# First loads in one queue in the order of use, and the context's normalisation and constants moved from VectorE to GpSimd

## The diff under test

The loads of `keys` and `queries` are issued by SyncE right after `first`, on the queue that carries the other loads, instead of by ScalarE on a second queue. GpSimd normalises the context in place, scales `w1c` and adds `bo` to `X`. VectorE takes the context's statistics behind the first keys and queries, and then goes to the row minima. The counts of warm matmuls at the start change.

```diff
 def load_first(sp, nc, t, s, dram):
     sp.dma_start(t["first"][:, :], dram["first"]).then_inc(s["first_loaded"], 16)
+    sp.dma_start(t["keys"][:, :], dram["keys"]).then_inc(s["keys_loaded"], 16)
+    sp.dma_start(t["queries"][:, :], dram["queries"]).then_inc(s["queries_loaded"], 16)
     sp.dma_start(t["values"][:, :], dram["values"]).then_inc(s["values_loaded"], 16)
...
 def gpsimd_program(pool, nc, t, s, dram):
...
     root_scale(pool, st, nc, t, t["cmv"][:, :, 1], t["cr1"][:, :], t["crstd"][:, :], LN_EPS, s["c_scales"])
+    for j in range(KT):
+        ins = nc.gpsimd.tensor_scalar(t["CN"][:, j, :], t["CN"][:, j, :], t["cmv"][:, j, 0:1], t["crstd"][:, j:j + 1],
+                                      ALU.subtract, ALU.mult)
+    ins.then_inc(s["cn_ready"], 1)
...
     low_parts(1)
+    pool.wait_ge(s["consts_loaded"], 16)
+    for f, c in enumerate((-1.0 / (SQ * SK), -1.0 / SQ, 1.0 / (SQ * (SK - 1.0) * (SK / 2) ** 2))):
+        nc.gpsimd.tensor_scalar(t["w1c"][:, f, :], t["w1c"][:, f, :], c, None, ALU.mult).then_inc(s["w1c_ready"], 1)
+    pool.wait_ge(s["xn_ready"], 1)
+    nc.gpsimd.tensor_tensor(t["X"][:, :, :], t["X"][:, :, :],
+                            t["boB"].rearrange("p (a d) -> p a d", a=1).to_broadcast([P, QT, D]), ALU.add).then_inc(s["bo_added"], 1)
...
     def temperature1(i):
+        pe.wait_ge(s["w1c_ready"], 3)
...
     pe.wait_ge(s["zeros_set"], 1)
-    keep_busy(nc, t, 16, 1)
+    keep_busy(nc, t, 10, 1)
     pe.wait_ge(s["first_loaded"], 16)
-    keep_busy(nc, t, 6, 1)
+    keep_busy(nc, t, 2, 1)
     pe.wait_ge(s["xn_ready"], 1)
...
     keys(0)
-    keep_busy(nc, t, 3, 1)
     queries(0)
-    keep_busy(nc, t, 6, 1)
+    keep_busy(nc, t, 7, 1)
...
         if h == GH + 2:
-            keep_busy(nc, t, 2, 6)
+            keep_busy(nc, t, 4, 6)
             temperature1(0)
...
 def attention0_scalar(act, nc, t, s, dram):
-    act.dma_start(t["keys"][:, :], dram["keys"]).then_inc(s["keys_loaded"], 16)
-    act.dma_start(t["queries"][:, :], dram["queries"]).then_inc(s["queries_loaded"], 16)
...
 def attention0_vector(dve, st, nc, t, s):
...
-    dve.wait_ge(s["values_loaded"], 16)
-    token_stats(dve, st, nc, t["CN"], t["cstats"], t["cmv"], KT, s["c_stats"])
     keys0()
     dve.wait_ge(s["bq_ready"], 1)
     queries0()
-    dve.wait_ge(s["c_stats"], 1)
-    normed(dve, nc, t, t["CN"], t["CN"], t["cmv"], t["crstd"], KT, s["c_scales"], s["cn_ready"])
-    def constants():
...
+    dve.wait_ge(s["values_loaded"], 16)
+    token_stats(dve, st, nc, t["CN"], t["cstats"], t["cmv"], KT, s["c_stats"])
...
-    constants()
     row_min(0)
...
+    dve.wait_ge(s["bo_added"], 1)
     dve.wait_ge(s["wo0_mm"], 1)
```

More of the change, by code:

```diff
@@ L323, in semaphores @@
     dve_steps pool_steps v0_set zeros_set eps_set
-    x_stats x_root x_scale xn_ready xt_mm xt_ready k_mm k_high k_ready q_mm q_high q_ready v_mm v_out bq_ready k_whole q_whole
+    x_stats x_root x_scale xn_ready w1c_ready bo_added xt_mm xt_ready k_mm k_high k_ready q_mm q_high q_ready v_mm v_out bq_ready k_whole q_whole
     c_stats c_scales cn_ready ct_mm ct_out lv_ready
```

## The program it belongs to

```python
x = x + xattn0(layernorm(x), ctx, ctx)           # the change acts here
x = x + expert_ffn0(layernorm(x))                 # 8 experts, the best one
x = x + xattn1(ctx, layernorm(x), mask)           # keys and values from layernorm(ctx) and layernorm(x)
x = x + expert_ffn1(x)                            # 8 experts, the best two, and a shared one

# xattn0, for each head
qk = Q @ K.T
scores = qk / sqrt(8)
feats = [mean(scores), mean(max(scores, -1)), mean(var(softmax(scores), ddof=1))]
t = exp(clip(w3 @ gelu(w2 @ gelu(w1 @ feats + b1) + b2) + b3))
out = softmax(qk / (2 t)) @ V                     # then @ Wo.T + bo
```

## Baseline

| what | us |
|---|---|
| median of 3 runs (191.63 to 191.71) | 191.66 |
| the profiled execution | 191.8 |
| its span on the slowest core | 190.0 |
| PE busy in it | 180.3 |
| DVE busy in it | 115.0 |
| ACT busy in it | 116.0 |
| POOL busy in it | 44.0 |

### Its profile

One profiled execution on the slowest core, in us unless ns is written; L12 is line 12 of the kernel. 1 busy time (PEld: TensorE's weight loads), 2 busy tenths in 40 slices (PEclk: granted clock), 3 DMA queues, 4 the chain that ended last, 5 costly groups with the idle time before them and its releaser, 6 DMA issues.

```text
span 190.0 us, 3233 instructions; the slowest of 8 cores (188.4 to 190.0 us)
## 1 busy us (share of the span) xinstructions
PE 180.3 (95%) x1185; PEld 119.6 (63%) x1194; DVE 115.0 (61%) x307; ACT 116.0 (61%) x218; POOL 44.0 (23%) x49
## 2 busy tenths in 40 slices
PE   7998999999999999999999999999899999989893
PEld 2433454444344555566999997688677676646892
DVE  0379999998986130157231416497857757364895
ACT  3426998586867879756544565557676566414630
POOL 4020595499921200000675230000000000000000
PEclk9999999999999999999999999999999999999999
DMA  5999500000000420055740000025200000000000
GB/s 126 231 363 333 214 3 0 2 2 0 0 3 3 134 114 3 0 205 203 161 86 0 0 0 5 2 68 125 55 3 0 0 3 0 0 3 2 0 0 28
DMA packets 4119, 11.80 MB, mean 62 GB/s; under 512 B 488, under 2 KB 1800, under 8 KB 3464
## 3 DMA queue, kind: packets, MB, share of 16 engines
q1 hardware_dynamic: 3816, 10.80, 18.8%
q10 hardware_dynamic: 288, 0.80, 1.6%
HBM read 9.09 MB, written 0.13 MB: 49 GB/s over the span
## 4 chain that ended last, share of the span: by engine, by line
PE 71%; DVE 11%; ACT 7%; DMA 5%; issue 3%; POOL 1%; ACTq 0%; DVEq 0%; POOLq 0%
PE ps L106 15%; PE ps L117 14%; PE ps L1142 8%; PE ps L1404 6%; DMA queries<-in_queries 5%; PE ps L1381 4%; PE ps L667 4%; PE ps L575 4%; PE ps L629 4%; PE ps L1368 2%; ACT e1all L884 2%; PE ps L1369 1%; ACT L825 1%; PE ps L1685 1%; DVE e1all L1561 1%
## 5 line engine op out<-in xcount | busy, mean ns | idle before, releaser
L117 PE MATMUL ps<-zeros 128*128 128x512 bf16 x195 | 51.0, 397 | 2.2 <-DVE zeros L985 1.2
L117 PEld LDWEIGHTS ps<-zeros 128*128 128x128 bf16 x204 | 19.0, 101 | 26.0 <-issue 8.8
L884 ACT ACTIVATE e1all<-ps,minv 128x512 f32<-128x512 f32 x32 | 20.4, 698 | 9.0 <-DVE minv L1026 8.9
L106 PE MATMUL ps<-XnTp,W1p 128*128 128x256 f32 x150 | 21.7, 290 | 0.4 <-ACT XnTp L1171 0.3
L1470 ACT ACTIVATE e1all<-e1all,mn 128x768 f32<-128x768 f32 x16 | 15.0, 937 | 11.0 <-DVE mn L1561 10.8
L1068 DVE BATCH_NORM_STATS2 bst<-e1all 128x6 f32<-128x512 f32 x32 | 20.4, 680 | 0.4 <-ACT e1all L884 0.2
L1026 DVE TENSOR_REDUCE minv<-ps 128x2 f32<-128x1024 f32 x16 | 19.3, 1214 | 2.1 <-PE ps L575 2.1
L106 PEld LDWEIGHTS ps<-XnTp,W1p 128*128 128x128 f32 x150 | 18.8, 189 | 1.5 <-ACT XnTp L1171 0.8
L1177 ACT ACTIVATE e1all<-ps,late 128x256 f32<-128x256 f32 x32 | 12.5, 472 | 10.1 <-PE ps L106 10.1
L439 POOL TENSOR_TENSOR W1p<-W1raw,W1p 128x512 fp32r<-128x512 f32 (+1 forms) x10 | 15.4, 1545 | 0.8
L1142 PE MATMUL ps<-W,e1all 128*128 128x128 f32 x128 | 15.5, 276 | 0.0
(11 more groups left out here) (221 smaller groups left out, 303.6 us busy)
## 6 DMA issues: line engine op xcount, KB each, us to landing
W1raw<-in_eW SPq DMA_DIRECT2D x2, 1024.0 KB, 13.6
W<-in_eW SPq DMA_DIRECT2D x2, 1024.0 KB, 11.6
W1raw<-in_up SPq DMA_DIRECT2D x1, 1152.0 KB, 5.9
e1all<-in_wod SPq DMA_DIRECT2D x1, 832.0 KB, 9.1
e2all<-in_wqkv SPq DMA_DIRECT2D x1, 768.0 KB, 10.8
Kc<-e2all SPq DMA_DIRECT2D x2, 384.0 KB, 4.4
keys<-in_keys ACTq DMA_DIRECT2D x1, 516.5 KB, 6.1
Kc<-Kc SPq DMA_DIRECT2D x1, 384.0 KB, 3.9
```

What stands on the lines that cost most here:

```text
L106: mm = nc.tensor.matmul(out, lhsT(i), rhs(j), start=(n == 0), stop=(n == len(PASSES) - 1))
L117: nc.tensor.matmul(t["ps"][:, bank, :], t["zeros"][:, 0:P], t["zeros"][:, :], start=True, stop=True)
L884: a = nc.scalar.activation(t["e1"][h % NE1ST][:, q, :], ps[:, 2 * (h % 2) + q, :], ACT.Exp, scale=-1.0, bias=t["minv"][h // GH][:, h % SID ...
```

## Expected

The prediction took the queries' load, then VectorE's work before the first row minimum, and VectorE in the head loop as bounds. First row minimum 3.4 to 3.7 us earlier, taken as 3.5: 191.66 - 3.5, about 188.2 us; range 187.2 to 189.9.

## Timing with the edit

The kernel now needs 1.1% less time.

The changed kernel takes 189.56 us (median of 7 runs, 189.31 to 190.97) against 191.71 us of the kernel before in the same comparison: ratio 0.9894, 95% interval 0.9869 to 0.9919, so about 2.15 us less. In a few runs the cores of one die had a lower clock and took some per cent longer; no comparison here uses them. The profiled execution took 189.72 us, with a span of 187.9 us on the slowest core.

The account below looks back on a forecast made before the run.

Parts of the forecast that it names:

- The kernel waits for data, not for an engine: Ahead of the first attention: the chain stands 9.11 us in the load of the queries' weights, which land at 10.29.
- VectorE puts the statistics between the first score and the first row minimum: Before the head loop: statistics (0.77 us of chain), context normalisation and constants hold the first row minimum until 14.92 us.
- The queries land at 7 to 8, first score near 10.0: Start: 992,000 bytes at 209 GB/s take 4.7 us; queries land at 7 to 8 instead of 10.29, first score 10.0, not 12.73.
- First row minimum at 11.2 to 11.5: Start of the head loop's row minima on VectorE: 11.2 to 11.5 against 14.92 us, so 3.4 to 3.7 us earlier.
- From there on VectorE is full, so a head loop that starts earlier ends earlier by as much, and nothing later hangs on it: Head loop: VectorE, busy 13.00 of 13.00 us from 20 to 33, sets a fixed cycle; the 3.5 us start gain lasts.
- GpSimd takes the rest, and the transposed context and the scaled constants are wanted much later: Work moved off VectorE: GpSimd does it, and its results are needed much later; no time was put on it.
- Nothing later hangs on an absolute time: Behind the head loop's start: nothing is tied to a fixed time, so the whole 3.5 us reaches the end.
- The strongest way to slower: First two heads: fewer warm-up matmuls and a gap leave TensorE at half pace, 4.4 us more, near 192.6 us; slower 0.05.

## Looking back

### Why the prediction was right, and its gain 1.4 us too large

The main cause of the measured 2.15 us (191.71 to 189.56) is the earlier first score of the head loop: 10.79 instead of 12.73 us on the slowest core. Three parts of the change act on it together. The loads in the order of use bring x at 3.79 instead of 5.79 and the queries at 8.5 instead of 10.3; the shorter filler (the warm matmuls at the start) lets TensorE use that; and the statistics moved behind the first keys and queries keep it from pausing. With the old filler put back into the changed kernel the gain fell to 0.43% (ratio 0.9957); with the new loads and the shorter filler, but VectorE's and GpSimd's work as before, there was none (1.0001); with VectorE's and GpSimd's part alone (old loads, all old counts) it was 0.1% (0.9989). The old loads with the shorter filler were not run; that the loads are needed is read from the trace of the kernel before, where the queries landed only at 10.29.

- "The kernel waits for data, not for an engine": half right. The chain of the kernel before does stand in the load of the queries, but TensorE's own program, with its 22 warm matmuls, came to the first queries no earlier: with the new loads and the old filler the first queries started at 10.50 us, against 10.49 before, and the first score came at 12.50. The prediction took the shorter filler as room for the gain; it is a condition of it.
- "VectorE puts the statistics between the first score and the first row minimum": misread. In the kernel before they run from 10.49 to 11.55 us, ahead of the first score. It changes the sum little: with VectorE's and GpSimd's part alone the first score moved by 0.19 us.
- "The queries land at 7 to 8, first score near 10.0": right in kind, late by 0.5 to 0.8 us on the slowest core. The estimate took the 992,000 bytes of the first three loads at 209 GB/s from 2 us on. The engines moved 205 GB/s, so 1,025,000 bytes by 7.0 us, and yet the keys landed at 7.4 and the queries at 8.5: not all that had moved by then belonged to these three. It also left out the spread between cores (first scores from 9.76 to 10.79 us), of which the slowest counts.
- "First row minimum at 11.2 to 11.5": 11.62 on the slowest core. To this point the sum held but for 0.3 us: 3.22 us earlier, 3.5 taken.
- "From there on VectorE is full, so a head loop that starts earlier ends earlier by as much, and nothing later hangs on it": this is the step that failed. Between 20 and 33 us the trace of before shows VectorE busy for 13.00 of 13.00 us, but TensorE for 12.95, and TensorE runs its warm matmuls in order whether they are needed or not. Its lead at the first score was 1.94 us; it gained 0.59 more by losing its pause ahead of the third head's score (4.09 us behind the first, 4.68 before), and a little in the next step (2.64 in all). VectorE's lead came down to the same: 3.22 us at the first row minimum, 2.66 behind the eighth head's statistics, the difference lost in waits for scores. With ten warm matmuls fewer in the first eight heads the kernel took 188.76 us, 0.8 less than the changed one.
- "GpSimd takes the rest, and the transposed context and the scaled constants are wanted much later": right. GpSimd took 3.14 us for the normalisation, VectorE 1.12, and TensorE's transposes of the context did not wait for it.
- "Nothing later hangs on an absolute time" had a second hole: behind the third head's score 0.43 us went back. VectorE's products for the temperature (`ksum`) start 0.48 to 0.50 us behind the start of the statistics' last step on every core of the changed kernel and of all its variants with the new VectorE program, and 0.09 to 0.10 on every core of the kernel before and of its variant with the new loads and start counts. GpSimd waits for them before it splits weights for a later block, in a train without a pause that lasts beyond the second softmax's start. That the late products shift this train, and the train the clamp of the next point, is read from the traces, where both amount to 0.4 us; no run moved the products alone.
- The way from there to TensorE: a small clamp of VectorE from SBUF to SBUF (128x8) ends only when GpSimd's running subtraction ends, before (47.25 and 47.22 us) as after (45.00 and 44.98). That clamp leads to the first exponentials of the second softmax, so from there on the lead is 2.24 us. With the clamp reading PSUM, and two warm matmuls fewer ahead of the temperature, it took 0.17 us, and the stretch from the first score to the end was 176.5 us on all cores, against 177.1 to 177.2 with the two matmuls fewer alone; the kernels' times do not tell these two apart (ratio 0.9872 to before in both). VectorE's small operations ended at 44.91 and 45.10 us in these two kernels, GpSimd's subtractions at 44.88 and 45.06. The Trainium skill, page "SBUF — State Buffer", section "Who interferes with whom", says that VectorE and GpSimd share one pair of SBUF ports, that whoever issues first holds it for a whole instruction, and that `tensor_scalar` can enter a mode that needs it. The traces agree with that; the mode itself they do not show.
- The two warm matmuls that the change adds ahead of the temperature, which the prediction does not price, cost nothing here: with two instead of four TensorE was 0.42 us earlier, the clamp waited 0.43 us longer (1.23 against 0.80), and the kernel took 189.42 us, not clear of the changed kernel's 189.56.
- "The strongest way to slower", TensorE left at the half pace of its start by the shorter filler: not in the changed kernel. Its eleven warm matmuls behind the first scores took 2.37 us on the path, 0.22 each, and the granted clock reads 1.00 from 9 to 14.9 us. (The clock alone would not settle it: it also reads 1.00 from 2 to 7 us of the kernel before, where 13 matmuls took 5.00 us.) A near relative came with the new loads and the shorter filler but VectorE's work as before: TensorE, already at full pace, paused 1.62 us ahead of the first score, its clock read 0.50 between 14 and 16 us on the slowest core, and the third head's score came 1.1 us later behind the first than on the cores whose clock held. That hit two of eight cores, and one that had paused 2.22 us kept its clock, so the pause alone does not decide it. In the changed kernel, with the statistics behind the first keys and queries, TensorE waited at most 0.28 us ahead of the first score.

So of the 1.4 us by which the gain fell short, 0.28 were missing at the first row minimum, 0.56 went in the head loop and 0.42 at the temperature, and about 0.1 further on. The time lies in the forecast's range (187.2 to 189.9) because the range reached 1.7 us above the forecast, not because a loss behind the first row minimum was foreseen: the sum had no term for one.

The start of `x` two microseconds earlier comes from the order of the loads. Before, `first` shared the DMA engines with `keys` on the second queue and landed 5.0 us after its issue; in one queue, ahead of `keys`, it landed after 3.0 us. The Trainium skill, page "DMA: Bandwidth & Descriptors", section "Queues, rings and completion order", says that each DMA engine takes turns between the queues that have work for it. The traces agree with that.

Left open: why the products start 0.4 us later. The profile names no engine that VectorE waited for ("issue"), and GpSimd was idle. It goes with VectorE's program, but no run took it apart. Open too is why the clock fell on some cores and not on others.

### What to carry to other kernels

When two engines are both above 99% busy in a loop, shortening the work ahead of one of them pays only as far as the other follows; an engine that is kept busy with filler counts as busy, and the filler has to be cut together with the waits that it filled. Loads that land earlier need a shorter filler behind them, and a filler that was cut needs the pause gone too: with a pause left, TensorE's clock fell on two of eight cores here and took the gain. A small VectorE operation on the path, from SBUF to SBUF beside a long train of GpSimd work, ended here only with GpSimd's running instruction; reading PSUM avoided that wait.

### What the runs showed of the hardware

- A VectorE `tensor_scalar` of 128x8 from SBUF to SBUF took 0.78 to 1.26 us beside GpSimd's subtraction of 128x512, on every core of the seven kernels that have it, and ended within 0.04 us behind it. With its input in PSUM it took 0.17.
- With the new loads and VectorE's work as before, the granted clock of TensorE on the slowest core read 0.50 from 14 to 16 us, where TensorE had been busy 0.38 of the 2 us from 10 to 12. The fall came behind the pause, not in it: in the window from 12 to 13 the clock still read 1.00. On one more core it fell behind a pause of 1.95 us; on the other six it stayed at 1.00 up to 20 us behind pauses of 0.99 to 2.22 us.
- The granted clock reads 1.00 in the first microseconds, too, where 13 matmuls took 5.00 us (2 to 7 us of the kernel before) and the next 8 took 1.50.
- Four tiles of the normalisation (128x128, two operands per token) took GpSimd 3.14 us and VectorE 1.12.
